# A new instruction order for a fused feed-forward, attention, feed-forward block on Trainium2, with fewer experts scaled on ScalarE and GpSimd's rstd and shift as two steps

## Chip, cores and metric

The kernel runs on the eight cores of one Trainium2 chip. Each core takes one of eight sequences of 1024 tokens by 128 features, all with the same weights and without exchange between cores. The metric is the device time in microseconds of the slowest core; lower is better.

## What is computed

Cut to what matters, for one sequence x of shape (1024, 128), all in float32:

```
def ffn(y):                                   # 8 experts, top 2
    scores = y @ gate_w + gate_b
    comb   = zeros_like(scores); comb[top2] = scores[top2]
    h      = relu(einsum('nd,edh->neh', y, w1) + b1)
    eo     = einsum('neh,ehd->ned', h, w2) + b2
    return einsum('ne,ned->nd', comb, eo)

def attention(y):                             # serial over tokens
    s = shift_by_one_token(y)
    k = (y*tmk + s*(1-tmk)) @ Wk.T            # v likewise with tmv
    r = sigmoid(y*tmr + s*(1-tmr)) @ Wr.T
    q = max(u + k, w); e1 = exp(-w-q); e2 = exp(u+k-q)
    a = e1*a + e2*v;  b = e1*b + e2           # one step a token
    return (a/b * r) @ Wo.T + bo

x = x + 0.5*ffn(layernorm(x))
x = x + attention(layernorm(x))
x = x + 0.5*ffn(layernorm(x))
```

## The kernel before

A core works on four units of 256 tokens (two tiles of 128). The eight experts go in four pairs. A pair is numbered j: 0 to 15 are the pairs of the first feed-forward network (FFN), four for each unit, 16 to 31 those of the second. So pair 5 is unit 1, experts 2 and 3, of the first FFN, and pair 22 is unit 1, experts 4 and 5, of the second.

For a unit of an FFN the steps are: statistics of the tokens on VectorE (`stat`, `mom`), the reciprocal standard deviation on GpSimd (`rstd`: add epsilon, L472, then a power, L474), the norm (`norm`), on VectorE (L762) or on ScalarE (L608); ScalarE's form needs the negated mean from VectorE (`neg`, L753) and the product of it with rstd from GpSimd (`shift`, L478). TensorE turns the result (`yT0`, `yT1`, L948); ScalarE copies it as a high part (`hi`, L615), VectorE subtracts for a low part (`lo`, L770). From both TensorE makes the gate's scores (`score`, L962, L963); VectorE finds the best two (`sc`, `best`, `comb`), GpSimd splits the weights (`cs`), TensorE turns them (`cT`), ScalarE copies (`cC`), TensorE makes the bias (`bias`) and VectorE adds it to the residual (`xb`, L818). For each pair TensorE runs `up` (L986, L987, L990; six matmuls into one of three Z banks), ScalarE `relu` (L636), TensorE `down` (L1013, into one of two O banks). A down bank is emptied by VectorE, which multiplies by the gate's weight and adds (`sum`, L844, one instruction for each expert and tile), or, for experts in the table SCALED, by ScalarE, which only scales into SBUF (`wa`, L592); GpSimd then adds the two experts of a pair (`fold`, L501) and adds that to the residual (`join`, L520, XA), ahead of `xb`.

The attention of a unit lies between: the norm with key L, `y2T` and `y2` (the turn and its copy), the difference of neighbours (`diff`, or `diffP` on GpSimd, L558), the mixes (`mix_k`, `mix_v`, `mix_r`, L859), `kv` (L1024, L1026) and `r` (L1032) on TensorE, the sigmoid and decays by exp and log on ScalarE (`sgE`, `sgL`, `sgX`, `dec`), `ev` and two scans on VectorE (L884), `lnB` and `rcp` on ScalarE, the quotient on GpSimd (`wkvP`, L564), `wkvr` (L891), `o` (L1039) and `x2` (L896), which adds `x1b` (GpSimd, L551) and so makes the input of the second FFN.

All five engines run from one list, ORDER (L50 to L76), written out by hand: each engine walks it and issues the steps that are its own, and waits are on semaphores, counted from the same list. Names there are step and unit (`norm1.2`: second FFN, unit 2) or step and pair (`down.22`). So what stands between two steps in an engine's queue is decided by ORDER alone. Three more tables go with it: SCALED, by FFN and unit, names the experts that ScalarE scales; NORM_ON_ACT names the norms on ScalarE; FILL names how many idle matmuls on `ident` (L925) stand ahead of a TensorE step, behind the wait for its bank. Each matmul on float32 operands shows as two passes in the trace, so one filler is two rows there.

Of the kernel before, what the change touches and what calls it, by code (L numbers as in the profile page):

```python
# [51 lines left out]
score0.0 mom0.1 relu.0 w1lo.1 rstd0.1 neg0.1 sc0.0 up.1 w1hi.2 best0.0 w1hi.3 w1lo.2 w1lo.3 norm0.1 up.2 comb0.0
cs0.0 relu.1 up.3 stat0.2 b2hi.0 stat0.3 yT0.1 cT0.0 down.0 hi0.1 mom0.3 mom0.2 cC0.0 rstd0.3 b2lo.0 relu.3 lo0.1
down.1 neg0.2 relu.2 rstd0.2 norm0.3 bias0.0 up.4 xb0.0 sum.0 up.5 norm0.2 score0.1 relu.4 sum.1 down.2 relu.5 up.6
sc0.1 sum.2 down.3 relu.6 best0.1 yT0.2 comb0.1 up.7 sum.3 hi0.2 down.5 relu.7 lo0.2 x1b.0 statL.0 score0.2 wa.5
cs0.1 momL.0 up.10 sc0.2 rstdL.0 up.11 relu.10 up.8 normL.0 relu.11 fold.5 best0.2 cT0.1 down.4 comb0.2 cC0.1 relu.8
join.5 bias0.1 y2T.0 cs0.2 xb0.1 up.9 y2.0 sum.4 yT0.3 down.8 hi0.3 relu.9 diff.0 lo0.3 down.6 mix_v.0 wa.8 mix_r.0
up.12 sum.6 sgE.0 fold.8 down.9 sgL.0 relu.12 mix_k.0 down.7 join.8 wa.9 kv.0 sum.7 sgX.0 fold.9 score0.3 dec.0
down.12 x1b.1 sc0.3 best0.3 join.9 statL.1 cT0.2 up.13 comb0.3 cC0.2 momL.1 scanB.0 wa.12 rstdL.1 bias0.2 down.10
xb0.2 ev.0 relu.13 up.14 negL.1 scanA.0 cs0.3 normL.1 down.11 sum.10 fold.12 relu.14 y2T.1 join.12 r.0 y2.1 sum.11  # L60
down.13 lnB.0 diffP.1 rcp.0 up.15 mix_k.1 wa.13 wkv.0 cT0.3 mix_v.1 down.14 wkvr.0 cC0.3 relu.15 fold.13 statL.2 o.0
momL.2 kv.1 mix_r.1 x2.0 join.13 negL.2 stat1.0 bias0.3 down.15 dec.1 rstdL.2 xb0.3 mom1.0 sum.14 rstd1.0 normL.2
scanB.1 sum.15 lnB.1 y2T.2 x1b.2 y2.2 rcp.1 neg1.0 diffP.2 statL.3 norm1.0 momL.3 ev.1 rstdL.3 sgE.1 mix_r.2 yT1.0
sgL.1 scanA.1 sgX.1 hi1.0 mix_k.2 r.1 sgE.2 wkvP.1 lo1.0 sgL.2 negL.3 up.16 mix_v.2 normL.3 wkvr.1 x1b.3 score1.0
sgX.2 kv.2 sc1.0 relu.16 best1.0 comb1.0 o.1 dec.2 cs1.0 down.16 x2.1 stat1.1 up.17 wa.16 mom1.1 ev.2 rstd1.1 cT1.0
scanB.2 up.19 relu.17 scanA.2 up.18 cC1.0 relu.19 fold.16 neg1.1 y2T.3 down.17 norm1.1 join.16 bias1.0 down.19 y2.3
xb1.0 relu.18 diffP.3 sum.17 yT1.1 r.2 hi1.1 lnB.2 mix_r.3 down.18 rcp.2 lo1.1 sgE.3 mix_k.3 up.22 mix_v.3 sgL.3
wkvP.2 sum.18 up.21 relu.22 up.20 wkvr.2 relu.21 sum.19 o.2 relu.20 kv.3 x2.2 store.0 stat1.2 score1.1 dec.3 mom1.2
down.20 sc1.1 rstd1.2 best1.1 comb1.1 up.23 neg1.2 scanB.3 wa.20 cs1.1 down.21 ev.3 norm1.2 scanA.3 cT1.1 down.22
cC1.1 fold.20 sgX.3 yT1.2 lnB.3 r.3 hi1.2 join.20 rcp.3 bias1.1 lo1.2 relu.23 wkvP.3 up.27 xb1.1 sum.21 score1.2  # L70
relu.27 up.24 sc1.2 wkvr.3 up.25 relu.24 best1.2 sum.22 o.3 relu.25 down.23 x2.3 comb1.2 stat1.3 down.24 cs1.2
mom1.3 sum.23 rstd1.3 up.26 wa.24 cT1.2 store.1 down.25 norm1.3 cC1.2 relu.26 fold.24 yT1.3 bias1.2 hi1.3 join.24
down.26 lo1.3 xb1.2 up.28 sum.25 score1.3 relu.28 up.31 sc1.3 best1.3 up.29 comb1.3 relu.31 sum.26 cs1.3 down.27
relu.29 cT1.3 down.28 sum.27 cC1.3 bias1.3 up.30 xb1.3 store.2 sum.28 down.29 relu.30 down.30 sum.29 sum.30 down.31
sum.31 store.3
# [1006 lines left out]
```

## Time and profile before

| | |
|---|---|
| median of the runs | 93.94 us (93.55 to 94.34, 2 runs) |
| profiled execution | 93.72 us |
| span of its slowest core, core 3 | 91.9 us |
| spans of the eight cores | 89.6 to 91.9 us |
| busy on core 3: TensorE, VectorE, ScalarE, GpSimd | 82.1, 68.9, 62.1, 39.3 us |

The span runs from a core's first instruction to its last; the execution's own time has what lies around it besides. Busy times overlap between engines. A matmul's end is modelled and matmuls are pipelined, so the distance between two starts says more than a duration. PE is TensorE, DVE is VectorE, ACT is ScalarE and POOL is GpSimd.

### The profile page before, as it was taken

How to read it: one execution, taken by the hardware profiler on the slowest of the kernel's cores; microseconds unless marked ns; L12 is line 12 of the kernel's file. 1: busy time of each engine (PE TensorE's matmuls, PEld its weight loads, DVE VectorE, ACT ScalarE, POOL GpSimd, SP SyncE). 2: the span in 40 equal slices, each digit the busy share in tenths (PEclk: the TensorE clock that was granted, in tenths of full speed). 3: DMA queues.
4: the chain of work that ended last, by engine and by line, in shares of the span. 5: the costliest groups of instructions: out<-in, count | busy, mean ns of one | idle time of the engine just before them, and what ended most of it. 6: DMA issues, size and time to landing. Idle time of an engine off the chain costs nothing.

```text
span 91.9 us, 2078 instructions; the slowest of 8 cores (89.6 to 91.9 us)
## 1 busy us (share of the span) xinstructions
PE 82.1 (89%) x608; PEld 77.2 (84%) x608; DVE 68.9 (75%) x286; ACT 62.1 (68%) x174; POOL 39.3 (43%) x90
## 2 busy tenths in 40 slices
...
## 3 DMA queue, kind: packets, MB, share of 16 engines
...
## 4 chain that ended last, share of the span: by engine, by line
PE 34%; DVE 29%; POOL 17%; issue 12%; DMA 3%; ACT 1%; DVEq 0%; POOLq 0%
DVE OUT L844 15%; PE O L1013 12%; PE Z L986 4%; PE Z L987 4%; PE Z L990 4%; DMA X<-x 3%; POOL rstd L474 3%; POOL XA L520 3%; POOL rstd_L L474 2%; PE O L925 2%; POOL fold L501 2%; DVE XB L818 2%; PE TR L948 2%; DVE st L737 2%; DVE X L896 1%
## 5 line engine op out<-in xcount | busy, mean ns | idle before, releaser
L1013 PE MATMUL O<-w_f,H 128*128 128x128 f32 x252 | 33.6, 279 | 1.4 <-DVE OUT L844 1.3
L1013 PEld LDWEIGHTS O<-w_f,H 128*128 128x128 f32 x252 | 30.5, 191 | 2.8 <-DVE OUT L844 2.6
L636 ACT ACTIVATE H<-Z,pack 128x256 f32<-128x256 f32 x64 | 26.3, 482 | 7.7 <-PE Z L990 7.7
L986 PE MATMUL Z<-y_hi,w_hi 128*128 128x256 f32 x64 | 20.9, 327 | 0.1
L990 PE MATMUL Z<-y_lo,w_hi 128*128 128x256 f32 x64 | 19.0, 297 | 0.0
L987 PE MATMUL Z<-y_hi,w_lo 128*128 128x256 f32 x64 | 18.8, 294 | 0.0
L986 PEld LDWEIGHTS Z<-y_hi,w_hi 128*128 128x128 f32 x64 | 13.1, 205 | 0.7 <-ACT y_hi L615 0.3
L990 PEld LDWEIGHTS Z<-y_lo,w_hi 128*128 128x128 f32 x64 | 13.0, 203 | 0.2
L987 PEld LDWEIGHTS Z<-y_hi,w_lo 128*128 128x128 f32 x64 | 13.1, 205 | 0.0
L844 DVE SCALAR_TENSOR_TENSOR OUT<-O,comb,OUT 128x128 f32<-128x128 f32 x42 | 12.6, 343 | 0.7
L844 DVE SCALAR_TENSOR_TENSOR X<-O,comb,X 128x128 f32<-128x128 f32 x36 | 10.2, 342 | 1.5 <-PE O L1013 0.9
L592 ACT ACTIVATE S<-O,comb 128x128 f32<-128x128 f32 x32 | 9.2, 373 | 2.1 <-DVE comb L805 1.8
L501 POOL TENSOR_TENSOR fold<-S 128x256 f32<-128x256 f32 x8 | 6.3, 783 | 5.4 <-ACT S L592 5.3
L925 PE MATMUL O<-ident 128*128 128x128 f32 x20 | 5.4, 444 | 2.1 <-POOL ident L456 1.6
L472 POOL TENSOR_SCALAR var_eps<-mv 128x2 f32<-128x2 f32 x8 | 1.9, 237 | 11.8 <-DVE mv L746 11.8
L770 DVE TENSOR_TENSOR y_lo<-TR,y_hi 128x256 fp32r<-128x256 f32 x8 | 3.4, 421 | 4.6 <-ACT y_hi L615 4.6
L925 PEld LDWEIGHTS O<-ident 128*128 128x128 f32 x20 | 4.6, 328 | 2.5 <-POOL ident L456 1.6
L474 POOL TENSOR_TENSOR rstd<-var_eps,minus_half 128x2 f32<-128x2 f32 x8 | 6.2, 776 | 0.7
L615 ACT ACTIVATE y_hi<-TR 128x256 fp32r<-128x256 f32 x8 | 3.1, 382 | 4.6 <-PE TR L948 4.5
L737 DVE BATCH_NORM_STATS2 st<-X 128x6 f32<-128x128 f32 x16 | 3.7, 281 | 3.2 <-DMA X<-x 3.1
L493 POOL CAST comb_split<-comb 128x32 fp32r<-128x32 f32 x8 | 1.7, 208 | 10.3 <-DVE comb L805 10.3
L551 POOL TENSOR_TENSOR X1B<-X,pack 128x256 f32<-128x256 f32 x4 | 2.5, 636 | 7.3 <-DVE X L844 7.3
...
## 6 DMA issues: line engine op xcount, KB each, us to landing
...
```

The costliest lines, as they stand in the source:

```text
L474: nc.gpsimd.tensor_tensor(rstd[k][:, here(u)], var_eps[k][:, here(u)], minus_half[:], ALU.pow).then_inc(rstd_made[k], 1)
L501: nc.gpsimd.tensor_tensor(fold[:, n % S_RING], S[:, n % S_RING, 0:UNIT], S[:, n % S_RING, UNIT:2 * UNIT], ALU.add).then_inc(fold_made, 1)
L592: last = nc.scalar.activation(S[:, n % S_RING, at:at + P], o_bank(j)[:, at:at + P], ACT.Copy, scale=comb[f][:, u * TILES + c, e:e + 1])
L636: last = nc.scalar.activation(h_slot(j)[:, toks(k)], z_bank(j)[:, toks(k)], ACT.Relu, bias=b1_col[:, e:e + 1])
L737: last = nc.vector.bn_stats(st[k][:, n], LN[k][:, n])
L770: nc.vector.tensor_tensor(y_lo[f][:, toks(u)], TR[:, 0:UNIT], y_hi[f][:, toks(u)].bitcast(F32), ALU.subtract).then_inc(lo_made[f], 1)
L844: nc.vector.scalar_tensor_tensor(out=dst[:, t], in0=out_bank(j, c)[:, k * UNIT + c * P:k * UNIT + (c + 1) * P], scalar=comb[f][:, t, e:e + ...
L925: nc.tensor.matmul(bank[:, 0:P], ident[:], ident[:], start=True, stop=True)
L986: nc.tensor.matmul(z, w1_hi[:, e], y_hi[f][:, toks(u)], start=True, stop=False)
L987: nc.tensor.matmul(z, w1_lo[:, e], y_hi[f][:, toks(u)], start=False, stop=False)
L990: last = nc.tensor.matmul(z, w1_hi[:, e], y_lo[f][:, toks(u)], start=False, stop=True)
L1013: last = nc.tensor.matmul(out_bank(j, c)[:, at:at + P], h_slot(j)[:, at:at + P], w2_f[:, PAIR * p + k], start=True, stop=True)
```

## The change

It does five things. ORDER is a new list, for all engines. SCALED names eleven experts in place of sixteen: before, eight whole pairs (5, 8, 9, 12, 13, 16, 20, 24); now four whole pairs (5, 8, 12, 16) and three single experts (one each of pairs 18, 20, 21), whose other expert VectorE sums as usual; a single expert needs no fold. NORM_ON_ACT loses `('0', 1)` and `('1', 0)`, which VectorE now does, and gains `('0', 3)`. FILL names other places. And GpSimd's `rstd` step ends with the power; the shift is a step of its own, `shift`, which ORDER can put later. The line numbers of the changed kernel are four or five lower from there on.

```diff
-FILL = {'up.2': 1, 'y2T.2': 5, 'yT1.0': 5, 'r.1': 3}
+FILL = {'score0.0': 2, 'up.2': 1, 'down.11': 1, 'r.1': 2, 'down.22': 5, 'yT1.2': 1, 'yT1.3': 1}
...
-SCALED = (((), (2, 3), (0, 1, 2, 3), (0, 1, 2, 3)), ((0, 1), (0, 1), (0, 1), ()))
-
-NORM_ON_ACT = [('0', 1), ('0', 2), ('1', 0), ('1', 1), ('1', 2), ('L', 1), ('L', 2), ('L', 3)]
+SCALED = (((), (2, 3), (0, 1), (0, 1)), ((0, 1, 5), (0, 2), (), ()))
+
+NORM_ON_ACT = [('0', 2), ('0', 3), ('1', 1), ('1', 2), ('L', 1), ('L', 2), ('L', 3)]
...
-zero.0 zero.1 stat0.0 mom0.0 gatew.0 rstd0.0 vectors.0 norm0.0 w1hi.0 yT0.0 w1lo.0 hi0.0 lo0.0 w1hi.1 up.0 stat0.1
...
+zero.1 zero.0 stat0.0 mom0.0 gatew.0 rstd0.0 norm0.0 w1hi.0 vectors.0 yT0.0 w1lo.0 hi0.0 lo0.0 w1hi.1 score0.0
...
-                    if (k, u) in NORM_ON_ACT:
-                        pool.wait_ge(neg_made[k], nth(f"neg{k}", u))
-                        pool.wait_ge(rstd_made[k], n)
-                        nc.gpsimd.tensor_tensor(shift[k][:, here(u)], neg_mean[k][:, here(u)], rstd[k][:, here(u)], ALU.mult).then_inc(shift_made[k], 1)
-                return step
-
-            def shift_only(k):
+                return step
+
+            def shift_of(k):
                 def step(u):
                     pool.wait_ge(neg_made[k], nth(f"neg{k}", u))
-                    pool.wait_ge(rstd_act_made[k], nth(f"rsA{k}", u))
+                    pool.wait_ge(*rstd_ready(k, u))
                     nc.gpsimd.tensor_tensor(shift[k][:, here(u)], neg_mean[k][:, here(u)], rstd[k][:, here(u)], ALU.mult).then_inc(shift_made[k], 1)
...
-                    mine = [n for s, n in order if s == f"shift{k}" or s == f"rstd{k}" and (k, n) in NORM_ON_ACT and (k, n) not in RSTD_ON_ACT]
-                    act.wait_ge(shift_made[k], mine.index(u) + 1)
+                    act.wait_ge(shift_made[k], nth(f"shift{k}", u))
```

TensorE, from the last down projections of the first FFN to the first up projection of the second, before (O is a down bank, TR a turn, AT attention, Z an up bank; `y_hi0` belongs to the first FFN, `y_hi1` to the second):

```order
L998 MATMUL SM<-b2_split,combT0 128x256
L1013 MATMUL O1<-w2_f,H 128x128 x4
L925 MATMUL TR<-ident 128x128 x5
L948 MATMUL TR<-ident,Y_L 128x128 x2
L925 MATMUL TR<-ident 128x128 x5
L948 MATMUL TR<-ident,Y_1 128x128 x2
L925 MATMUL AT<-ident 128x128 x3
L1032 MATMUL AT<-mixed_r,att_T 128x256
L986 MATMUL Z1<-y_hi1,w1_hi 128x256
```

The same engine now, from the turn of the second FFN's unit 0 on to `down.16`; first the turn:

```order
L1008 MATMUL O0<-w2_f,H 128x128 x4
L943 MATMUL TR<-ident,Y_1 128x128 x2
L920 MATMUL AT<-ident 128x128 x2
L1027 MATMUL AT<-mixed_r,att_T 128x256
L981 MATMUL Z1<-y_hi1,w1_hi 128x256
```

and, behind up.16, score1.0 and up.18, from down.16 on:

```order
L1008 MATMUL O1<-w2_f,H 128x128 x4
L967 MATMUL SM<-ident,comb_split0 128x128
L1034 MATMUL TR<-att_T,wkvr 128x128 x2
L1008 MATMUL O0<-w2_f,H 128x128 x4
L993 MATMUL SM<-b2_split,combT0 128x256
L981 MATMUL Z0<-y_hi1,w1_hi 128x256
```

The first of these five-row and six-row pieces begins with down.11; in the second the O0 row is down.13. Three down projections of the first FFN's unit 3 (13, 14, 15), its `cT` and its `bias` now stand behind the first up projections of the second.

VectorE around x2 of unit 0 (L896 before, L891 now), before:

```order
L737 BN_STATS st_L<-X1 128x6 x2
L746 BN_AGGR mv_L<-st_L 128x2 x2
L859 SCALAR_TENSOR_TENSOR mixed_r<-diff,pack,yT 128x256
L896 TENSOR_TENSOR X2<-TR,X1B 128x256
L753 TENSOR_SCALAR neg_mean_L<-mv_L 128x2
L737 BN_STATS st_1<-X2 128x6 x2
L818 TENSOR_TENSOR XB0<-SM,XA0 128x256
L746 BN_AGGR mv_1<-st_1 128x2 x2
L844 SCALAR_TENSOR_TENSOR X1<-O0,comb0,XB0 128x128 x2
L844 SCALAR_TENSOR_TENSOR X1<-O0,comb0,X1 128x128 x2
L884 SCALAR_TENSOR_TENSOR B_<-e1,B_,e2 128x256
L844 SCALAR_TENSOR_TENSOR X1<-O1,comb0,X1 128x128 x4
```

and now:

```order
L839 SCALAR_TENSOR_TENSOR X1<-O1,comb0,X1 128x128 x2
L854 SCALAR_TENSOR_TENSOR mixed_v<-diff,pack,yT 128x256
L891 TENSOR_TENSOR X2<-TR,X1B 128x256
L854 SCALAR_TENSOR_TENSOR mixed_k<-diff,pack,yT 128x256
L732 BN_STATS st_1<-X2 128x6 x2
L854 SCALAR_TENSOR_TENSOR mixed_r<-diff,pack,yT 128x256
L741 BN_AGGR mv_1<-st_1 128x2 x2
L839 SCALAR_TENSOR_TENSOR X1<-O0,comb0,X1 128x128 x4
L777 SCALAR_TENSOR_TENSOR sc_part0<-SM,half_bias 128x16
L780 SCALAR_TENSOR_TENSOR sc0<-SM,sc_part0 128x2x8
L757 TENSOR_SCALAR Y_1<-X2,mv_1,rstd_1 128x128 x2
```

The sums ahead of x2 are fewer, two mixes and a sum (sum.10) stand behind it, and the norm of unit 0 of the second FFN (`Y_1`) is on VectorE. The negated mean of that unit, which stood behind the last row of the piece before, is gone.

TensorE at down.22 (the O0 row below the fillers now; the O0 row below `comb_split1` before), before:

```order
L1013 MATMUL O1<-w2_f,H 128x128 x4
L972 MATMUL SM<-ident,comb_split1 128x128
L1013 MATMUL O0<-w2_f,H 128x128 x4
L948 MATMUL TR<-ident,Y_1 128x128 x2
L1032 MATMUL AT<-mixed_r,att_T 128x256
```

and now:

```order
L1008 MATMUL O0<-w2_f,H 128x128 x4
L1008 MATMUL O1<-w2_f,H 128x128 x4
L1034 MATMUL TR<-att_T,wkvr 128x128 x2
L967 MATMUL SM<-ident,comb_split1 128x128
L1019 MATMUL AT<-mixed_k,att_T 128x256
L1021 MATMUL AT<-mixed_v,att_T 128x256
L993 MATMUL SM<-b2_split,combT1 128x256
L920 MATMUL O0<-ident 128x128 x5
L1008 MATMUL O0<-w2_f,H 128x128 x4
L920 MATMUL TR<-ident 128x128
L943 MATMUL TR<-ident,Y_1 128x128 x2
```

The first two rows now are down.20 and down.21; o, kv and bias stand between them and down.22, and five fillers ahead of it.

## Rows read from the trace of the kernel before

**Rows 1.** Spans: core, span, mean granted clock of TensorE.

```profile
core 3: 91.9 us, clock 1.000
```

**Rows 2.** The page, first and fourth part: busy share and count; engines of the chain.

```profile
PE 82.1 (89%) x608; PEld 77.2 (84%) x608; DVE 68.9 (75%) x286; ACT 62.1 (68%) x174; POOL 39.3 (43%) x90
...
PE 34%; DVE 29%; POOL 17%; issue 12%; DMA 3%; ACT 1%; DVEq 0%; POOLq 0%
```

**Rows 3.** TensorE's timeline, 43 to 51 us: start, duration, instruction, idle before.

```profile
43.47 1.05 PE L1013 MATMUL O<-w_f,H 128*128 128x128 f32 x8
44.36 1.28 PE L925 MATMUL TR<-ident 128*128 128x128 f32 x10
...
48.54 0.44 PE L948 MATMUL TR<-ident,Y 128*128 128x128 f32 x2 [0.17 <-ACT Y L608]
...
50.20 0.45 PE L986 MATMUL Z<-y_hi,w_hi 128*128 128x256 f32 x1
```

**Rows 4.** TensorE's timeline, 52 to 69 us: later waits and one pair kv, o.

```profile
52.34 0.70 PE L1024 MATMUL AT<-mixed_k,att_T 128*128 128x256 f32 x2 [0.58 <-DVE wkvr L891]
...
53.75 1.06 PE L1013 MATMUL O<-w_f,H 128*128 128x128 f32 x8
...
60.53 1.16 PE L1013 MATMUL O<-w_f,H 128*128 128x128 f32 x8 [0.72 <-DVE OUT L844]
...
68.44 0.30 PE L972 MATMUL SM<-ident,comb_split 128*128 128x128 f32 x1 [0.30 <-POOL comb_split L495]
```

**Rows 5.** VectorE's timeline, whole span.

```profile
3.96 0.49 DVE L737 BATCH_NORM_STATS2 st<-X 128x6 f32<-128x128 f32 x2 [3.11 <-DMA X<-x]
...
6.03 0.60 DVE L762 TENSOR_SCALAR Y<-X,mv,rstd 128x128 f32<-128x128 f32 x2 [0.72 <-POOL rstd L474]
...
25.22 1.56 DVE L762 TENSOR_SCALAR Y_L<-X,mv_L,rstd_L 128x128 f32<-128x128 f32 x2 [0.83 <-POOL rstd_L L474]
...
32.85 1.13 DVE L844 SCALAR_TENSOR_TENSOR X<-O,comb,X 128x128 f32<-128x128 f32 x4 [0.86 <-PE O L1013]
...
42.89 0.42 DVE L896 TENSOR_TENSOR X<-TR,X1B 128x256 f32<-128x256 f32 x1
...
47.15 0.16 DVE L753 TENSOR_SCALAR neg_mean<-mv 128x2 f32<-128x2 f32 x1
...
58.78 0.42 DVE L818 TENSOR_TENSOR XB<-SM,XA 128x256 f32<-128x256 f32 x1 [1.80 <-POOL XA L520]
...
74.10 0.41 DVE L896 TENSOR_TENSOR X<-TR,X1B 128x256 f32<-128x256 f32 x1
...
76.77 1.04 DVE L762 TENSOR_SCALAR Y<-X,mv,rstd 128x128 f32<-128x128 f32 x2
78.81 0.42 DVE L770 TENSOR_TENSOR y_lo<-TR,y_hi 128x256 fp32r<-128x256 f32 x1 [1.01 <-ACT y_hi L615]
...
89.23 0.73 DVE L844 SCALAR_TENSOR_TENSOR OUT<-AT,comb,OUT 128x128 f32<-128x128 f32 x2
```

**Rows 6.** The chain of waits at unit 1: start, length, instruction.

```profile
53.95 0.44 DVE X L896
...
55.68 1.12 POOL rstd L474
```

**Rows 7.** GpSimd's timeline, 45 to 59 us.

```profile
45.15 0.71 POOL L474 TENSOR_TENSOR rstd<-var_eps,minus_half 128x2 f32<-128x2 f32 x1
47.38 0.19 POOL L478 TENSOR_TENSOR shift<-neg_mean,rstd 128x2 f32<-128x2 f32 x1 [1.53 <-DVE neg_mean L753]
...
58.02 0.73 POOL L520 TENSOR_TENSOR XA<-X,fold 128x256 f32<-128x256 f32 x1
```

**Rows 8.** Groups of instructions, costliest first: count, busy us, mean ns, idle before.

```profile
L844 DVE SCALAR_TENSOR_TENSOR OUT<-O,comb,OUT 128x128 f32<-128x128 f32 x42 | 12.6, 343 | 0.7
...
L592 ACT ACTIVATE S<-O,comb 128x128 f32<-128x128 f32 x32 | 9.2, 373 | 2.1 <-DVE comb L805 1.8
...
L615 ACT ACTIVATE y_hi<-TR 128x256 fp32r<-128x256 f32 x8 | 3.1, 382 | 4.6 <-PE TR L948 4.5
```

More of the change, by code:

```diff
@@ L50 @@
 ORDER = """
-zero.0 zero.1 stat0.0 mom0.0 gatew.0 rstd0.0 vectors.0 norm0.0 w1hi.0 yT0.0 w1lo.0 hi0.0 lo0.0 w1hi.1 up.0 stat0.1
[L52 to L75, printed above, removed]
+zero.1 zero.0 stat0.0 mom0.0 gatew.0 rstd0.0 norm0.0 w1hi.0 vectors.0 yT0.0 w1lo.0 hi0.0 lo0.0 w1hi.1 score0.0
@@ new lines @@
+stat0.1 w1lo.1 up.0 mom0.1 sc0.0 rstd0.1 up.1 w1hi.2 best0.0 relu.0 w1lo.2 norm0.1 up.2 w1hi.3 relu.1 comb0.0 w1lo.3
+down.0 cs0.0 relu.2 stat0.2 stat0.3 cT0.0 yT0.1 b2hi.0 mom0.2 up.3 cC0.0 rstd0.2 b2lo.0 hi0.1 bias0.0 lo0.1 down.1
+relu.3 xb0.0 neg0.2 shift0.2 sum.0 score0.1 norm0.2 up.5 sc0.1 down.2 sum.1 relu.5 up.6 mom0.3 sum.2 rstd0.3 down.3
+relu.6 neg0.3 best0.1 up.4 shift0.3 sum.3 norm0.3 yT0.2 up.7 hi0.2 relu.4 x1b.0 statL.0 down.5 lo0.2 relu.7 momL.0
+comb0.1 score0.2 rstdL.0 wa.5 up.9 sc0.2 cs0.1 normL.0 up.10 relu.9 fold.5 best0.2 cT0.1 y2T.0 comb0.2 cC0.1 up.8
@@ new lines @@
+join.5 y2.0 relu.10 bias0.1 diff.0 cs0.2 down.4 xb0.1 relu.8 mix_v.0 down.6 mix_k.0 sum.4 kv.0 mix_r.0 cT0.2 down.7
+sum.6 dec.0 up.11 sum.7 sgE.0 down.8 sgL.0 sgX.0 x1b.1 statL.1 down.9 wa.8 ev.0 momL.1 scanB.0 yT0.3 rstdL.1 r.0
+cC0.2 hi0.3 negL.1 scanA.0 bias0.2 lnB.0 down.10 shiftL.1 rcp.0 fold.8 lo0.3 normL.1 up.15 wkv.0 relu.11 join.8
+wkvr.0 y2T.1 up.12 y2.1 xb0.2 diffP.1 o.0 sum.9 relu.12 score0.3 up.13 relu.15 mix_v.1 down.12 x2.0 relu.13 mix_k.1
+stat1.0 kv.1 mix_r.1 mom1.0 sum.10 sgE.1 rstd1.0 up.14 dec.1 sc0.3 down.11 norm1.0 sgL.1 best0.3 scanB.1 yT1.0 sgX.1
```

16 lines of the change are left out of this document (15 added, 1 removed).

## The prediction

> **What bounds the kernel now.** I read the spans of the cores first: core 3 is the slowest [rows 1]. Its profiled execution took 93.72 us, so 1.8 us lie outside its span, and it stands 0.22 us under the median of 93.94. A measurement of this kernel can tell about 2% from no change, 1.9 us. Next the page's first and fourth parts [rows 2]: TensorE is busy for 89% of the span, VectorE for 75%, and the chain that ended last runs over TensorE, VectorE and GpSimd in turn; no engine is full. So the question is where TensorE stands still, and its timeline answers it [rows 3]: the last down projection of the first FFN starts at 43.47, ten passes on `ident` (five fillers) begin at 44.36, and the first up projection of the second FFN starts only at 50.20. In these 5.84 us the needed work is three small steps (y2T.2, yT1.0, r.1; the second takes 0.44). The reader is to see there that every matmul of the first FFN has been spent before the input of the second exists. Smaller holes follow at 52.34, 60.53 and 68.44 [rows 4].
>
> Last I read VectorE's timeline [rows 5] and, from the chain of waits, the piece of unit 1 [rows 6]. What opens the second FFN for a unit is x2 (L896), at 42.89 for unit 0, 53.95 for unit 1 and 74.10 for unit 3. Behind x2.0 stands a queue, not arithmetic: the negated mean waits its turn on VectorE until 47.15, GpSimd's shift waits 1.53 us for it [rows 7], and the ScalarE norm waits for the shift.
>
> **The change, part by part.** *Work that changes engines.* By the table, sixteen experts were scaled on ScalarE (32 instructions, 0.373 us mean) [rows 8] and eleven are now: ScalarE loses 10 x 0.373 = 3.7 us. GpSimd loses four folds and one join. VectorE gains ten weighted sums; 42 of them fill 12.6 us, 0.30 each [rows 8], so 3.0 us, and one norm net (0.1 and 1.0 come, 0.3 goes), 0.60 [rows 5]: 3.6 us. VectorE runs from 3.96 to 89.23 + 0.73 = 89.96 [rows 5], 86.0 us, of which 68.9 busy [rows 2]: idle 17.1 us. It takes 3.6 us more without loss only if as much idle time goes; that is the second rival below.
>
> *Place one, the hole (term 1).* In the new order x2.0 stands earlier in VectorE's queue. Ahead of it are eight sums, not nine (4 x 0.30 = 1.2 us), and the scores of unit 3, the statistics of unit 2 and two mixes have gone behind it: some eleven instructions, by the engine's mean of 68.9 / 286 = 0.24 [rows 2] 2.6 us. VectorE is spared two delays before it: the norm that took 1.56 us in place of 0.60, and the 0.86 for which it waited for a down projection [rows 5]. Together 1.2 + 2.6 + 1.0 + 0.9 = 5.7: x2.0 at about 37.2. From x2 to the start of the rstd power takes 55.68 - 53.95 = 1.73 us when nothing stands between [rows 6], the power 0.71 [rows 7]. norm1.0 is now on VectorE, needs neither neg nor shift, and takes 0.60; the transpose about 0.3, ScalarE's copy 0.38 [rows 8]. That is 3.7; two mixes stand between (0.24 to 0.5 each, say 0.8), while sum.10 and the scores of unit 3 lie in the time of the power; and r.1 stands ahead of up.16 on TensorE, behind unit 1's ev and two fillers (four passes at 0.89 / 8 = 0.11): about 1.3. So up.16 starts at 37.2 + 5.8 = 43.0, not 50.20. But TensorE then still owes three down projections of unit 3 (0.89 each, 43.47 to 44.36 [rows 3]) and three small steps, 3.2 us in all; they come behind up.16, where the old order had nothing. Net 50.2 - 43.0 - 3.2 = -4.0 us. Bounds: 0 if the chain to x2.0 keeps its length, -5.3 if r.1 costs nothing.
>
> *The split of rstd and shift* has no price of its own: the same instructions run, less one, and GpSimd no longer stands in front of a missing neg (1.53 us, within term 1). Where rstd, neg and shift follow at once, nothing changes.
>
> *Place two, units 0 and 1 of the second FFN (term 2).* TensorE waits 0.58 for wkvr and 0.72 for a bank that unit 0's sums free late [rows 4]; these sums wait 1.80 for GpSimd's XA [rows 5]. In the new order other TensorE work (three downs) stands at the first place, and the join of unit 0 has more steps between it and its sum. I take both as gone: -1.3 (bounds 0 and -1.8).
>
> *Place three, a new wait (term 3).* Unit 1 of the second FFN now scales one expert of pair 20 and one of pair 21 on ScalarE, and its bias step xb1.1 waits for both joins. down.22 needs the bank of down.20, so it waits for sum.20, which waits for xb1.1, join.21, wa.21 and down.21. Queued behind it on TensorE are yT1.2, r.3 and all of units 2 and 3. The chain: two scalings 2 x 0.373, the exp of the gate that stands between 0.4, the join 0.73 [rows 7], xb 0.4, two sums 0.6, five hops of about 0.1: 3.4 us. TensorE has beside it o.2 and kv.3 (a kv and an o together 53.75 - 52.34 = 1.4 [rows 4]) and two small steps, 0.3; it stands 1.7, and the five fillers ahead of down.22 (10 x 0.11) make it 2.8. The old order has here 0.30 [rows 4] and about 0.4 at the next copy. That would be +2.1; but behind down.22 stands norm1.2, which comes late in either case, so I take +1.6 (bounds 0 and +3).
>
> *The end (term 4).* From x2.3 (74.10) to the last sum (89.96) take 15.9 us. In it stand a norm of 1.04 and a wait of 1.01 for ScalarE's copy [rows 5]. The new order puts sum.24 into that wait, but sum.24 is new on VectorE, so the wait pays for it and no more; comb1.2 moves ahead of x2.3 (0.3), and the norm's neighbours on GpSimd, fold and XA, are gone (1.04 - 0.60 = 0.4). Net -0.6 (bounds 0 and -1.2). The stores after the last sum stay.
>
> *The start (term 5).* The scores and two fillers come ahead of up.0, while down.0 comes three steps earlier. I count +0.3 (bounds -0.5 and +1).
>
> *What the sum leaves out (term 6).* norm1.0 now runs on VectorE beside GpSimd's additions. The rows show such a norm at 1.56 and 1.04, and one at 0.60 [rows 5]; GpSimd's power took 1.12 in unit 1 [rows 6] and 0.71 elsewhere [rows 7]. I add 0.5 for norm1.0, 0.2 for a stretched GpSimd step at place three and 0.3 for hops longer than I took: +1.0 (bounds 0 and +2). The Trainium skill, GPSIMD Engine Reference, section Specifications, says that GpSimd shares its SBUF interface with VectorE and that VectorE instructions in a two-port mode or with two SBUF inputs contend for it. By that rule the two new norms pay whenever GpSimd works, and five fewer GpSimd additions take occasions away; term 6 would be nearer 0.5 and the time 90.2. The trace agrees that the two slow each other (1.56 against 0.60); how often they meet in the new order no row shows.
>
> Sum: -4.0 - 1.3 + 1.6 - 0.6 + 0.3 + 1.0 = -3.0 us; 93.72 - 3.0 = 90.7 us.
>
> **The rivals.** *All goes well*: the wait of place three hides behind norm1.2, and terms 5 and 6 cost nothing. Then -4.0 - 1.3 - 0.6 = -5.9: 87.8 us. For it: TensorE needs norm1.2 next anyhow; against it: down.22 cannot start before sum.20.
>
> *VectorE becomes the bound, and it is slower.* Place: down banks that ScalarE used to empty are emptied by VectorE's sums, with two banks in the ring. If the 17.1 us of VectorE's idle time are waits on the chain x2, norm, copy, low part, which no order shortens, they stay and the 3.6 us come on top: 97.3 us. It decides from the point where VectorE's idle time stays above 17.1 - 3.6 = 13.5 us. For it: VectorE has the second largest share of the chain, 29% [rows 2]. Against it: its largest waits (1.80, 1.01, 0.86) and the queue ahead of 47.15 [rows 5] belong to one order.
>
> *The hole moves and the end does not.* The end hangs on x2.3 by 15.9 us. If the attention of unit 3 is set by scans and exponentials that both orders run unit after unit, x2.3 comes only 1 us sooner, and the time is 93.72 - 1.0 - 0.6 = 92.1 us or a little more. For it: from x2.0 to x2.1 lie 11.1 us, from x2.1 to x2.3 20.2, an even pace. Against it: that pace has the holes of TensorE inside.
>
> **How the numbers follow.** The forecast, 90.7 with 1.3 us to either side, gets 0.56; all well 0.13; the hole moves 0.22; VectorE the bound 0.09. The likeliest is 90.7. For the range, one in ten may lie below 88.2 (most of the first rival) and one in ten above 93.6 (the second, and a little of the third). Faster by over 2% (under 92.06): forecast and first rival, 0.69; within 2%: the third, 0.22; slower by over 2% (over 95.8): 0.09.
>
> **What would show it.** In the new profile up.16 (the first up on y_hi1) starts near 43, matmuls of the first FFN follow it, and no run of ten passes on `ident` stands before it. x2 stands near 37.2 for unit 0 and 71 for unit 3. TensorE waits 1 to 2 us before the five fillers ahead of down.22, its releaser a sum or XA. VectorE's busy time is near 72.5 and its idle time near 10.5. I am wrong if x2.0 comes after 40, if x2.3 comes after 73, or if VectorE's idle time stays over 13.5.

## The result and the profile after

The changed kernel takes 90.13 us (median of 11 runs, 89.16 to 90.90) where the kernel before took 93.97 in the same comparison: ratio 0.957, 95% interval 0.952 to 0.961, faster by 4.3%. Medians here and below are over all runs and ratios over the runs in the faster of two states that these programs show, so that the two need not divide out. The forecast was 90.7 us, range 88.2 to 93.6.

The spans of two cores (the slowest and the fastest) and the page's first and fourth part, to hold against [rows 1, 2]:

```profile
core 0: 85.7 us, clock 0.997
...
core 5: 88.7 us, clock 1.000
```

```profile
PE 79.9 (90%) x606; PEld 76.4 (86%) x606; DVE 70.2 (79%) x297; ACT 58.7 (66%) x162; POOL 33.9 (38%) x84
...
PE 46%; DVE 27%; issue 7%; ACT 7%; POOL 5%; DMA 4%; DVEq 0%; POOLq 0%; ACTq 0%
```

The profiled execution took 90.57 us. TensorE's share of the chain rose from 34% to 46% and GpSimd's fell from 17% to 5%: more of that chain is TensorE's own work. VectorE's busy time rose by 1.3 us, not by the 3.6 forecast. The groups of the sums show that these cost what was said (28.3 us before, 31.2 after, for 3.0 forecast); the norms went the other way, 3.8 us for four before, 3.0 for five after, because none met a fold or a join of GpSimd (below); the remaining 0.8 less is spread over small groups.

TensorE's timeline (start, duration, instruction, idle before) at the hole and at place three, to hold against [rows 3, 4]:

```profile
42.16 0.38 PE L943 MATMUL TR<-ident,Y 128*128 128x128 f32 x2
42.93 0.71 PE L920 MATMUL AT<-ident 128*128 128x128 f32 x4 [0.39 <-DVE ev L870]
...
43.73 0.47 PE L981 MATMUL Z<-y_hi,w_hi 128*128 128x256 f32 x1
...
47.34 1.06 PE L1008 MATMUL O<-w_f,H 128*128 128x128 f32 x8
...
50.38 1.16 PE L1008 MATMUL O<-w_f,H 128*128 128x128 f32 x8
...
65.11 1.35 PE L920 MATMUL O<-ident 128*128 128x128 f32 x10 [1.52 <-DVE OUT L839]
66.30 1.06 PE L1008 MATMUL O<-w_f,H 128*128 128x128 f32 x8
```

up.16 starts at 43.73, and three downs of the first FFN follow it (the first at 47.34, the last at 50.38). One wait of TensorE over half a microsecond is left behind 36 us: 1.52, released by a sum, and behind it the five fillers. VectorE's timeline, to hold against [rows 5]:

```profile
23.94 0.60 DVE L757 TENSOR_SCALAR Y_L<-X,mv_L,rstd_L 128x128 f32<-128x128 f32 x2
...
36.14 0.42 DVE L813 TENSOR_TENSOR XB<-SM,XA 128x256 f32<-128x256 f32 x1 [1.12 <-POOL XA L516]
...
38.14 0.41 DVE L891 TENSOR_TENSOR X<-TR,X1B 128x256 f32<-128x256 f32 x1
...
41.10 0.59 DVE L757 TENSOR_SCALAR Y<-X,mv,rstd 128x128 f32<-128x128 f32 x2
...
47.54 0.42 DVE L891 TENSOR_TENSOR X<-TR,X1B 128x256 f32<-128x256 f32 x1 [0.58 <-PE TR L1034]
...
62.53 0.42 DVE L891 TENSOR_TENSOR X<-TR,X1B 128x256 f32<-128x256 f32 x1 [0.22 <-PE TR L1034]
...
63.62 0.25 DVE L741 BATCH_NORM_AGGREGATE mv<-st 128x2 f32<-128x6 f32 x2
63.80 0.42 DVE L813 TENSOR_TENSOR XB<-SM,XA 128x256 f32<-128x256 f32 x1
...
71.30 0.42 DVE L891 TENSOR_TENSOR X<-TR,X1B 128x256 f32<-128x256 f32 x1 [0.18 <-issue]
```

The four lines L891 are x2 of units 0 to 3. Against the kernel before they come 4.75, 6.41, 2.18 and 2.80 us earlier (from 42.89, 53.95, 64.71 and 74.10), and the last sum ends 3.23 earlier (86.73, from 89.96). A milestone alone misleads here, since the order around it changed: one has to ask how much of TensorE's work is still owed behind it. The windows give that. In them the first figure after the stretch is its length, then the busy time and, in brackets, the count. First the down projections, then the up projections (bank Z), of the kernel before:

```profile
64.71:74.10 9.39, 3.68 (x28) 3.40 (x29) 1.00 0.06 17
74.10:91.90 17.80, 9.37 (x71) 8.19 (x69) 1.00 0.08 23
...
64.71:74.10 9.39, 3.72 (x24) 1.00 0.06 17
74.10:91.90 17.80, 4.42 (x30) 1.00 0.08 23
```

and of the kernel after:

```profile
62.53:71.30 8.77, 2.11 (x16) 2.02 (x16) 1.00 0.01 2
71.30:88.70 17.40, 8.18 (x64) 7.61 (x64) 1.00 0.09 25
...
62.53:71.30 8.77, 1.61 (x11) 1.00 0.01 2
71.30:88.70 17.40, 5.34 (x39) 1.00 0.09 25
```

Behind x2.2 the windows show 28 + 71 + 24 + 30 = 153 matmuls in the old order and 16 + 64 + 11 + 39 = 130 in the new one. A matmul that runs across the edge between two windows is counted in both, so these are a little high: by the order lists 12 downs of eight and 9 ups of six are owed, 150, and now 10 and 8, 128. At the pitch of about 0.11 us that the rows show (0.89 for eight) these 22 matmuls are 2.5 us. So at x2.2 the new order is ahead by 2.18 + 2.5 = 4.7 us. Behind x2.3 the debts are 101 and 103, so it is ahead by 2.80 - 0.2 = 2.6; at the end by 3.2. Up to x2.2 4.7 us are gained, at place three 2.1 are given back, and in the last stretch 0.6 are gained.

### The profile page after: what moved, and what is told of

It reads as the page before. It is cut to its first block, busy times and chain, and to the rows that moved or that the text cites. A ratio compares the mean times of both kernels' runs of the same rounds, so it can differ in the third digit from the quotient of the medians.

```text
span 88.7 us, 2070 instructions; the slowest of 8 cores (85.7 to 88.7 us)
## 1 busy us (share of the span) xinstructions
PE 79.9 (90%) x606; PEld 76.4 (86%) x606; DVE 70.2 (79%) x297; ACT 58.7 (66%) x162; POOL 33.9 (38%) x84
## 4 chain that ended last, share of the span: by engine, by line
PE 46%; DVE 27%; issue 7%; ACT 7%; POOL 5%; DMA 4%; DVEq 0%; POOLq 0%; ACTq 0%
PE O L1008 17%; DVE X L839 8%; DVE OUT L839 5%; PE Z L981 5%; PE Z L982 5%; PE Z L985 5%; PE O L920 5%; DMA X<-x 4%; ACT H L631 3%; PE TR L943 2%; DVE XB L813 2%; DVE st L732 2%; DVE X L891 1%; ACT S L588 1%; POOL rstd_L L474 1%
## 5 line engine op out<-in xcount | busy, mean ns | idle before, releaser
L1008 PE MATMUL O<-w_f,H 128*128 128x128 f32 x252 | 33.0, 276 | 0.1
L981 PE MATMUL Z<-y_hi,w_hi 128*128 128x256 f32 x64 | 21.4, 334 | 0.0
L839 DVE SCALAR_TENSOR_TENSOR OUT<-O,comb,OUT 128x128 f32<-128x128 f32 x44 | 13.2, 343 | 0.9 <-PE O L1008 0.2
L839 DVE SCALAR_TENSOR_TENSOR X<-O,comb,X 128x128 f32<-128x128 f32 x44 | 12.5, 340 | 0.4
L920 PE MATMUL O<-ident 128*128 128x128 f32 x32 | 7.2, 386 | 3.9 <-POOL ident L456 1.6
L920 PEld LDWEIGHTS O<-ident 128*128 128x128 f32 x32 | 6.1, 276 | 4.8 <-issue 1.8
L588 ACT ACTIVATE S<-O,comb 128x128 f32<-128x128 f32 x22 | 6.5, 375 | 0.1
L474 POOL TENSOR_TENSOR rstd<-var_eps,minus_half 128x2 f32<-128x2 f32 x8 | 5.7, 718 | 0.7
L560 POOL TENSOR_TENSOR wkv<-A_,rcp 128x256 f32<-128x256 f32 x3 | 2.2, 729 | 6.2 <-ACT rcp L660 3.3
```

The costliest lines, as they stand in the source:

```text
L474: nc.gpsimd.tensor_tensor(rstd[k][:, here(u)], var_eps[k][:, here(u)], minus_half[:], ALU.pow).then_inc(rstd_made[k], 1)
L588: last = nc.scalar.activation(S[:, n % S_RING, at:at + P], o_bank(j)[:, at:at + P], ACT.Copy, scale=comb[f][:, u * TILES + c, e:e + 1])
L839: nc.vector.scalar_tensor_tensor(out=dst[:, t], in0=out_bank(j, c)[:, k * UNIT + c * P:k * UNIT + (c + 1) * P], scalar=comb[f][:, t, e:e + ...
L920: nc.tensor.matmul(bank[:, 0:P], ident[:], ident[:], start=True, stop=True)
L981: nc.tensor.matmul(z, w1_hi[:, e], y_hi[f][:, toks(u)], start=True, stop=False)
L1008: last = nc.tensor.matmul(out_bank(j, c)[:, at:at + P], h_slot(j)[:, at:at + P], w2_f[:, PAIR * p + k], start=True, stop=True)
```

## The experiments

All are the changed kernel with edits, timed against the kernel before: e2 to e8 change one thing each, e1 moves one chain of steps, e1b adds fillers to e1, and e10 to e12 join several edits. Since the time is that of the slowest of eight cores, and the cores differ at the start (below), the last column gives a second reading ("none given": too few runs beside it for an interval): the span of each run's fastest core, averaged over the runs.

| kernel | median us | ratio to before (95%) | fastest core, us |
|---|---|---|---|
| before | 93.8 to 94.1 | 1 | 89.5 |
| changed kernel | 90.13 | 0.957 (0.952 to 0.961) | 85.6 |
| e1_x2_late | 95.76 | 1.024 (1.017 to 1.032) | 89.8 |
| e1b_x2_late_filled | 93.10 | 1.007 (0.998 to 1.016) | 88.6 |
| e2_norm10_act | 90.32 | 0.957 (0.949 to 0.966) | 86.1 |
| e3_no_fill22 | 89.28 | 0.956 (0.950 to 0.962) | 84.5 |
| e4_unit1_dve | 90.90 | 0.974 (0.967 to 0.981) | 86.4 |
| e5_shift_behind | 90.18 | none given | 85.7 |
| e6_four_more | 96.01 | 1.025 (1.013 to 1.037) | 90.0 |
| e7_up_first | 90.17 | 0.965 (0.959 to 0.970) | 85.6 |
| e8_busy7 | 89.43 | 0.952 (0.943 to 0.962) | 85.7 |
| e10_both | 87.56 | none given | 84.6 |
| e11_both_x2_first | 88.57 | none given | 85.2 |
| e12_fewer_fill | 88.59 | 0.939 (0.934 to 0.945) | 84.3 |

**x2.0 late again (e1, e1b).**

```diff
-mix_v.1 down.12 x2.0 relu.13 mix_k.1 stat1.0 kv.1 mix_r.1 mom1.0
+mix_v.1 down.12 relu.13 mix_k.1 kv.1 mix_r.1
...
-rstd1.0 up.14 dec.1 sc0.3 down.11 norm1.0 sgL.1 best0.3 scanB.1 yT1.0 sgX.1 ev.1 hi1.0 lnB.1 comb0.3
+up.14 dec.1 sc0.3 down.11 sgL.1 best0.3 scanB.1 x2.0 stat1.0 mom1.0 rstd1.0 sgX.1 ev.1 lnB.1 comb0.3 norm1.0 yT1.0 hi1.0
```

> The changed kernel with one thing undone: VectorE's sum x2.0 with its statistics (x2.0, stat1.0, mom1.0) stands again behind sc0.3, best0.3 and scanB.1, and norm1.0 behind comb0.3; TensorE's list is the same as in the changed kernel. In the changed kernel's profile x2.0 started at 38.1 us and the work that it now stands behind takes 3.3 us, so x2.0 starts near 41.4, the transpose yT1.0 near 43.9 (42.2 in the changed kernel), and TensorE stands about 1.7 us in front of it. Theory (the gain is that x2.0 and with it the second FFN's first up-matmul come earlier, the end hanging on it): time 91.5 to 92.5 us, +1.4 to +2.4 over the 90.1 of the changed kernel. Rival (the gain comes from elsewhere, fewer scaled pairs, fillers, the norms' places; x2.0 has slack): 89.8 to 90.6 us, the later waits shrink by what is lost here.

Neither: 95.76 us, 5.6 over the changed kernel. TensorE's timeline and the windows (length, busy PE, PEld, DVE, ACT, POOL, granted clock) show two costs where one was expected:

```profile
45.57 0.66 PE L943 MATMUL TR<-ident,Y 128*128 128x128 f32 x2 [3.66 <-DVE Y L757]
...
47.95 0.41 PE L982 MATMUL Z<-y_hi,w_lo 128*128 128x256 f32 x1
48.16 0.41 PE L985 MATMUL Z<-y_lo,w_hi 128*128 128x256 f32 x1
```

```profile
42.00:45.50 3.50, 0.00 (x0) 0.00 (x0) 2.72 (x13) 0.87 (x3) 1.32 (x4) 0.82 0.00 0
45.50:51.00 5.50, 5.43 (x24) 5.28 (x25) 3.17 (x13) 3.29 (x10) 2.70 (x4) 0.50 0.00 1
```

TensorE stood for 3.66 us before yT1.0 (1.7 was expected: x2.0 now also waits behind a scan that waits 1.19 for ScalarE). Then the granted clock is 0.50, its lower level of 1.2 GHz, for 5.5 us, and up-matmuls start 0.21 us apart instead of 0.12. So e1b adds ten fillers ahead of yT1.0:

```diff
-FILL = {... 'down.11': 1, 'r.1': 2, ...}
+FILL = {... 'down.11': 1, 'yT1.0': 10, 'r.1': 2, ...}
```

> The kernel of e1_x2_late with ten fillers (20 passes) ahead of yT1.0, so that TensorE works through the wait of 3.66 us that e1 showed there and that ended with a granted clock near half for 5.5 us (95.76 us). Theory A (e1's 5.6 us over the changed kernel are two costs: x2.0 late by 4.2 us, which the end feels as about 2.5 to 3, and the fallen clock, the rest): the granted clock stays at 1.0 in that stretch and the time is 92.0 to 93.4 us, so the hole alone is worth what term 1 says less a little. Theory B (the end has slack for unit 0; nearly all of e1's loss was the clock): 89.8 to 90.9 us. Theory C (the clock is no matter, lateness alone costs): 94.5 us or more.

Theory A: 93.10 us. The windows and TensorE's timeline of e1b:

```profile
45.00:51.00 6.00, 6.00 (x49) 5.87 (x50) 4.85 (x24) 5.37 (x17) 3.66 (x7) 1.00 0.02 4
```

```profile
42.34 2.50 PE L920 MATMUL TR<-ident 128*128 128x128 f32 x20 [0.92 <-DVE X L891]
...
45.99 0.43 PE L981 MATMUL Z<-y_hi,w_hi 128*128 128x256 f32 x1
```

The clock stays at 1.00. Counted from the start of down.11, up.16 comes 5.6 us later here (40.36 to 45.99) and 2.5 in the changed kernel (41.27 to 43.73): 3.2 us. The median rose by 3.0, the fastest core by 3.0. In this pair of kernels the end follows up.16 nearly one for one, and undoing the place of this one chain gives back 3.0 of the change's 3.8 us. The fallen clock was the rest of e1, 2.7 us in the median but 1.2 on the fastest core: in e1's profile all eight cores stood 3.65 to 3.67 us at this place, yet the mean granted clock of a span is 0.981 on five of them and 0.963 or 0.964 on three.

**The norm's engine (e2) and the split (e5).**

```diff
-NORM_ON_ACT = [('0', 2), ('0', 3), ('1', 1), ...]
+NORM_ON_ACT = [('0', 2), ('0', 3), ('1', 0), ('1', 1), ...]
...
+neg1.0 (behind mom1.0), shift1.0 (behind rstd1.0)
```

> The changed kernel with norm1.0 back on ScalarE, where the kernel before had it: VectorE gets neg1.0 (0.1 us) for norm1.0 (0.59 us), GpSimd gets shift1.0 (0.4 us), ScalarE two passes (0.8 us) between the exponentials of dec.1 and sgL.1, and TensorE's order stays. Theory (the norm's engine is not where the gain comes from): the norm starts 0.5 us later than on VectorE (one more step on GpSimd, hand-over), yT1.0 about 0.6 to 0.9 us later, 90.1 to 91.0 us. Rival (putting norms on VectorE is most of the gain): 91.5 us or more.

90.32 us, 0.2 more, within the spread of the runs (88.97 to 91.46); the fastest core loses 0.5. By the fastest core the norm's engine is worth half a microsecond.

```diff
-rstd1.1 relu.17 cT1.0 y2T.2 neg1.1 fold.16 sum.14 down.15 y2.2 cC1.0 shift1.1
+rstd1.1 shift1.1 relu.17 cT1.0 y2T.2 neg1.1 fold.16 sum.14 down.15 y2.2 cC1.0
```

> The changed kernel with every shift of GpSimd right behind its rstd again, as one step. By the order only one shift moves, that of unit 1 of the second FFN, ahead of the fold of pair 16. Theory (the split has no price of its own): 89.8 to 90.5 us, no difference. Rival (other work between rstd and shift is what saves the wait of 1.53 us that GpSimd had for a missing neg before): 91.0 us or more.

90.18 us, no difference (the fastest core 85.7 for 85.6). The cut shows the one shift whose place in GpSimd's own queue changes. The split that the title names, two steps instead of one, neither costs nor gains by itself in this order.

**Place three (e3, e4).**

```diff
-FILL = {... 'r.1': 2, 'down.22': 5, 'yT1.2': 1, ...}
+FILL = {... 'r.1': 2, 'yT1.2': 1, ...}
```

> The changed kernel without the five fillers in front of down.22 (10 passes, 1.35 us at 65.1 in its profile, behind a wait of 1.52 for sum.20). Theory of the prediction (they are on the path, 1.2 us): 88.9 to 89.4 us, and down.22 starts 1.2 us earlier. Rival (what comes after hangs on VectorE, which is busy with x2.2's norm meanwhile, so TensorE only waits later): 89.9 to 90.4 us, the wait turns up at yT1.2 (67.4). A second rival, by which the granted clock falls in a gap without work: slower than 90.4, with a row of the granted clock below 1.0 between 64 and 68 us.

The down behind the wait starts without them:

```profile
64.66 1.13 PE L1008 MATMUL O<-w_f,H 128*128 128x128 f32 x8 [1.49 <-DVE OUT L839]
```

From x2.2 (62.12 in this run) to down.22 are 2.5 us where the changed kernel has 3.8 (62.53 to 66.30). The fastest core gains 1.1, the median 0.85, and the next waits do not grow (yT1.2 follows without one). So the fillers were on the path, though the ratio alone, with its interval of 1.2%, could not have told.

```diff
-SCALED = (..., ((0, 1, 5), (0, 2), (), ()))
+SCALED = (..., ((0, 1, 5), (), (), ()))
...
-wa.20 wa.21 join.20 join.21
```

> The changed kernel with the pairs 20 and 21 wholly summed on VectorE (no wa.20, wa.21, join.20, join.21): four sum steps more on VectorE (4 x 0.28 = 1.1 us), two ScalarE scalings of 0.57 and two joins of 0.73 less, and xb1.1 no longer waits for join.21. Theory (the wait that the change made in front of down.22 is the chain down.21, wa.21, join.21, xb1.1, sum.20): TensorE's wait of 1.52 us there falls below 0.6 and the time is 89.0 to 90.0 us, since half of it goes into the four steps. Rival (VectorE is the bound there whatever ScalarE does): the wait stays above 1.2 and the time is 90.1 to 91.2 us.

The rival: 90.90 us, and the wait grew. VectorE's and TensorE's timeline and the windows of e4, whose lines are numbered one lower:

```profile
62.30 0.39 DVE L812 TENSOR_TENSOR XB<-SM,X 128x256 f32<-128x256 f32 x1
```

```profile
64.01 1.38 PE L919 MATMUL O<-ident 128*128 128x128 f32 x10 [1.90 <-DVE OUT L838]
```

```profile
64.00:69.00 5.00, 4.99 (x28) 4.81 (x29) 3.34 (x10) 1.85 (x5) 0.37 (x1) 0.66 0.00 0
```

Without any join xb1.1 starts 1.25 us behind x2.2 (61.05); with them 1.27 (62.53 to 63.80, above). The chain of scalings and joins, by which the prediction explained the wait, ends in time. What holds xb1.1 is VectorE's own queue: x2.2, its statistics and its moments stand ahead (the row at 63.62 is the last of them). The last join ends at 63.77 there, just in time, so it is one of two things that free xb1.1 together, and taking it away gains nothing. It only doubled sum.20's steps, and behind the longer stand the granted clock averages 0.66 from 64 to 69 us on this core (core 0, with a stand of 1.91 us, keeps 1.00). So the time of e4 holds a cost of the clock besides; the reading rests on the rows.

**The table (e6).**

```diff
-SCALED = (((), (2, 3), (0, 1), (0, 1)), ...)
+SCALED = (((), (2, 3), (0, 1, 2, 3), (0, 1, 2, 3)), ...)
...
-sum.9 sum.13
+wa.9 fold.9 join.9 wa.13 fold.13 join.13
```

> The changed kernel with the pairs 9 and 13 wholly scaled on ScalarE again (wa, fold and join back for both; sum.9 and sum.13 gone): eight ScalarE passes more (3.0 us), two folds and two joins more on GpSimd (2.9 us), eight sum steps less on VectorE (2.3 us). Theory (the gain is the order around the hole, not the table): xb0.2 waits some 1.4 us longer for the join of pair 9, which its shorter queue (1.2 us less in front of x2.0) pays back; the second FFN's first up-matmul moves by less than 1 us and the time is 90.0 to 91.2 us. Rival (the smaller table is what gains): 92 us or more. Rival by VectorE's load (VectorE is the bound of the changed kernel): 89.5 us or less.

My theory is refuted: 96.01 us. Yet up.16 hardly moved (43.47, 2.8 us behind down.11; 2.5 in the changed kernel); the loss comes after it. VectorE's and TensorE's timeline, core 0:

```profile
51.00 0.42 DVE L813 TENSOR_TENSOR XB<-SM,XA 128x256 f32<-128x256 f32 x1 [2.77 <-POOL XA L516]
```

```profile
50.45 1.16 PE L1008 MATMUL O<-w_f,H 128*128 128x128 f32 x8 [1.48 <-ACT S L588]
52.90 0.30 PE L967 MATMUL SM<-ident,comb_split 128*128 128x128 f32 x1 [1.29 <-POOL comb_split L491]
```

The bias step of unit 3 waits 2.77 us for the join of pair 13, whose down now runs after up.16, and TensorE stands twice. Behind the two stands the granted clock falls too, as in e1: from 52 to 58 us it averages 0.72 on this core, and between 0.58 and 1.00 on the eight. Three cores keep 1.00, and the fastest of them, at 89.8 us, is still 4.2 over the changed kernel's fastest ones, so the waits are the larger part. With the places that I gave the steps, the larger table does not go with the new order: this moves unit 3's downs behind the hole, and a scaled pair adds a scaling, a fold and a join to the time between its down and the unit's first sum. A better place might cost less; none was tried.

**The start (e7, e8).**

```diff
-FILL = {'score0.0': 2, 'up.2': 1, ...}
+FILL = {'up.2': 1, ...}
...
-lo0.0 w1hi.1 score0.0 stat0.1 w1lo.1 up.0
+lo0.0 w1hi.1 up.0 score0.0 stat0.1 w1lo.1
```

> The changed kernel with up.0 ahead of score0.0 again and without the two fillers in front of the scores; all else the same. Theory (term 5: the scores first cost 0.3 us): 89.7 to 90.1 us, the first up-matmul 0.3 to 0.5 us earlier. Rival (the scores first bring comb0.0 and the first sums earlier and so gain): 90.3 to 91.0 us. The granted clock near the start differs from core to core, and with fewer fillers there it may rise later: then the slowest core loses 0.5 us or more while the fastest cores don't.

90.17 us, the fastest core unchanged: the place of the scores and their fillers, the part of term 5 that e7 undoes, costs nothing.

```diff
-BUSY = {'ident': 5, 'x': 0, 'stats': 1, 'moments': 2, ...}
+BUSY = {'ident': 7, 'x': 0, 'stats': 1, 'moments': 1, ...}
```

> The changed kernel with seven pairs of passes on ident at its start instead of five, and one instead of two behind the first moments, so that TensorE has no gap between its first fillers and the arrival of x (0.73 us on the slowest core of the changed kernel, none on its fastest). Theory (cores whose first fillers run on without that gap get the full granted clock from 8.4 us on, others only at 9 to 15 us, and the time is that of the slowest core): the pitch of the up-matmuls falls to 0.12 us before 10 us on most cores and the time is 88.0 to 89.3 us, the spans of the cores lying within 1.5 us of each other. Rival (when the clock rises has nothing to do with the gap): 89.9 to 90.5 us and spans as far apart as before, 3 us.

Half of it: 89.43 us, just over the theory's range; the slowest cores average 87.5 us instead of 88.2, the fastest ones stay. What it is meant to act on shows in the changed kernel: TensorE's first fillers on core 5 and core 0, and the windows from 9 to 14 us of the two:

```profile
4.86 2.25 PE L920 MATMUL O<-ident 128*128 128x128 f32 x8 [0.73 <-DVE st L732]
...
1.62 4.85 PE L920 MATMUL O<-ident 128*128 128x128 f32 x18 [1.62 <-POOL ident L456]
```

```profile
9.00:14.00 5.00, 5.00 (x25) 5.00 (x26) 3.47 (x21) 1.98 (x5) 1.58 (x5) 1.00 0.16 56
...
9.00:14.00 5.00, 5.00 (x45) 4.87 (x43) 4.46 (x23) 4.34 (x13) 2.72 (x7) 1.00 0.19 67
```

Core 5, with a gap of 0.73 us in its fillers, runs 25 matmuls in that stretch, core 0, without one, 45; core 5's up-matmuls come at 0.12 us only from 15.2 on (the down ahead of them, at 13.84, is already at full pitch), core 0's from 8.5. The size of the gap does not order the cores, though: core 4, with 0.78 us, has the pitch from 9.3, core 6, with 0.42, from 11.0. In e8's profile seven of eight cores have it by 9.1. The eighth, core 2 (12.3), had no gap in its first fillers, but stood 0.91 us for the low part of y at 8.45; and core 3, early, lost as much in another way, 1.23 us in front of an up projection for its weights. So the gap is not all of it, and e8 shows a gain of 0.7 us, not how it comes about.

**Together (e10, e11, e12).** e10 joins the edits of e3 and e8; e11 and e12 change it once more:

```diff
-xb0.2 diffP.1 o.0 sum.9 relu.12 score0.3 up.13 relu.15 mix_v.1 down.12 x2.0
+xb0.2 x2.0 diffP.1 o.0 sum.9 relu.12 score0.3 up.13 relu.15 mix_v.1 down.12
...
-FILL = {'score0.0': 2, 'up.2': 1, 'down.11': 1, 'r.1': 2, 'yT1.2': 1, 'yT1.3': 1}
+FILL = {'score0.0': 2, 'yT1.3': 1}
```

> The changed kernel with the two edits that were faster alone: no fillers in front of down.22 (fastest core of each run 84.5 us on average in place of 85.6) and the longer first run of fillers (slowest core 87.5 in place of 88.2). If the two act in different places, as their profiles say, they add: 90.1 - 1.0 - 0.65 = 88.5 us, range 87.9 to 89.0. Rival (both act on the same thing, the clock of the late cores): 89.1 to 89.6 us.

> The kernel of e10_both with x2.0 directly behind xb0.2 on VectorE, ahead of sum.9 and mix_v.1 (1.4 us of work). Theory (the end follows x2.0 nearly one for one, as e1b_x2_late_filled showed in the other direction: 3.0 us for an x2.0 that came 4.3 us later against the sum ahead of it): x2.0 can start when o.0 is done, some 0.6 to 0.9 us earlier than in e10_both, and the time is 0.4 to 0.7 us less, 87.8 to 88.1 us. Rival (sum.9 frees the bank for down.12 later, TensorE waits there, nothing is gained or up to 0.5 lost): 88.4 to 89.0 us.

> The kernel of e10_both without the fillers of up.2, down.11, r.1 and yT1.2 as well (those of score0.0 and yT1.3, which stand in waits, stay). In e10_both's profile the four pass 0.22, 0.23, 0.45 and 0.24 us of TensorE's time behind waits under 0.6 us. Theory (a filler that TensorE has no wait to fill is on the path, as the five of down.22 were, about 1.1 us for ten passes): 0.5 to 1.0 us less than e10_both, 86.6 to 87.1 us, granted clock unchanged. Rival (they stand in time that TensorE would wait in anyway): 87.3 to 87.8 us. Second rival (a gap lets the granted clock fall, as in e1_x2_late): 88.5 us or more, with a stretch of up-matmuls at a pitch of 0.21 us in the middle of the run.

e10 beats both kernels: 87.56 us, 6.8% under the 93.94 of the kernel before beside it (the changed kernel's 90.13 is from another comparison). That is better than the sum of the two edits and below the range expected, which stays unexplained; its slowest cores average 85.9 us, 1.3 above the fastest. e11 missed on the wrong side, 1.0 us slower (0.65 on the fastest core), in the range of its rival. VectorE's timeline of the same core in e10 and in e11, and TensorE's at down.12 in both:

```profile
35.10 0.42 DVE L891 TENSOR_TENSOR X<-TR,X1B 128x256 f32<-128x256 f32 x1
...
35.83 0.48 DVE L732 BATCH_NORM_STATS2 st<-X 128x6 f32<-128x128 f32 x2
...
35.24 1.05 PE L1008 MATMUL O<-w_f,H 128*128 128x128 f32 x8
```

```profile
34.38 0.42 DVE L891 TENSOR_TENSOR X<-TR,X1B 128x256 f32<-128x256 f32 x1 [0.76 <-PE TR L1034]
...
36.55 0.48 DVE L732 BATCH_NORM_STATS2 st<-X 128x6 f32<-128x128 f32 x2
...
35.90 1.16 PE L1008 MATMUL O<-w_f,H 128*128 128x128 f32 x8 [0.40 <-DVE X L839]
```

x2.0 came 0.7 us earlier, but VectorE stood 0.76 for it, and the statistics behind it, still queued behind sum.9, came 0.7 later. As the rival said, sum.9 also freed its bank later: down.12 waits 0.40 us and starts 0.7 later. What counts is the chain's last step. In e12 the fastest core gained 0.3 us of the 0.5 to 1.0 expected: by this reading those four fillers stand mostly in time that TensorE waits anyway. Its median (six runs from 87.31 to 93.56 us), taken in another comparison, is 1.0 us worse than e10's and lies where the second rival put it, but the profiled execution has no such stretch (granted clock 0.992 or more on every core); what makes single cores late in its other runs stays open.

## Why the prediction came out as it did

*The hole and its neighbours (terms 1 and 2).* The mechanism held, and e1b shows that it carries the change. Terms 1, 2 and 5 with the 0.5 for norm1.0 came to -4.5 up to x2.2; -4.7 was measured. The step to x2.0 was 0.9 us off (38.14, not 37.2): VectorE meets a wait that I had not seen, 1.12 us for GpSimd's XA at 36.14. So up.16 came 0.7 later than forecast (43.73, not 43.0). That the stretch still came out within 0.2 us is partly luck: the 0.5 for norm1.0 and the 0.3 for the start, which did not come (below), made up for it. The waits of 0.58, 0.72 and 1.80 are gone as said.

*The split* has no price: e5.

*Place three (term 3).* The size was half a microsecond low, +2.1 for +1.6, though the raw figure was right (1.52 + 1.2 for the forecast 2.8). Its cause was named wrongly: e4 shows that the joins are not what the wait hangs on. And norm1.2 does not hide the fillers, as the lower value assumed: without them the fastest core gains 1.1 us.

*The end (term 4).* -0.6, as said.

*The start (term 5).* +0.3 was forecast; the part that e7 undoes is worth nothing, and the rest of the start was not tested.

*Term 6* failed in its largest part, the 0.5 for a slow norm1.0. GpSimd's timeline, first beside the slow norm of the kernel before (25.22 to 26.78, 1.56 us), then in the changed kernel beside the norm at 23.94 and around norm1.0:

```profile
25.15 0.74 POOL L501 TENSOR_TENSOR fold<-S 128x256 f32<-128x256 f32 x1
25.97 0.73 POOL L520 TENSOR_TENSOR XA<-X,fold 128x256 f32<-128x256 f32 x1
...
23.86 0.21 POOL L489 CAST comb_split<-comb 128x32 fp32r<-128x32 f32 x1
24.16 0.22 POOL L491 TENSOR_TENSOR comb_split<-comb,comb_split 128x16 fp32r<-128x16 f32 x1
...
40.27 0.71 POOL L474 TENSOR_TENSOR rstd<-var_eps,minus_half 128x2 f32<-128x2 f32 x1
43.29 0.21 POOL L489 CAST comb_split<-comb 128x32 fp32r<-128x32 f32 x1 [2.31 <-DVE comb L800]
```

GpSimd is idle from 40.98 to 43.29, and norm1.0 (41.10) takes 0.59. All five norms on VectorE take 0.59 or 0.60, also the one at 23.94, which runs beside two small steps of GpSimd; none runs beside a fold or a join. I priced an encounter without asking of the order whether the two meet. The Trainium skill, GPSIMD Engine Reference, section Specifications, says that the two engines share SBUF interfaces; that would have made the norm slow only while GpSimd works, and the trace agrees with the limit: no slow norm without a busy GpSimd. It also shows that not every work of GpSimd makes one slow (0.60 at 23.94).

*The rivals.* VectorE runs for 82.5 us (4.22 to 86.73) and its idle time is 82.5 - 70.2 = 12.3 us, under the 13.5 at which the second would decide, though above the 10.5 forecast. The third falls: x2.3 came at 71.30.
